# An attention kernel with 64 heads: two score banks read by one exponential of 1024 columns

**Profile.** The page is one execution under the profiler, slowest core; times in us unless marked ns, Lnnn a source line. Parts: engine busy times, 40 slices in busy tenths (PEclk is TensorE's granted clock), DMA queues, the critical chain, the costliest instruction groups (busy, mean ns, idle before and its releaser), DMA issues.

```text
span 2618.4 us, 65233 instructions
## 1 busy us (share of the span) xinstructions
PE 2563.8 (98%) x26424; PEld 704.6 (27%) x26424; DVE 2465.7 (94%) x2416; ACT 2455.2 (94%) x4734; POOL 1012.1 (39%) x1733
## 2 busy tenths in 40 slices
PE   7999999999999999999999999999999999999999
PEld 4552222222222222222222222222222222222223
DVE  6779999999999999999999999999999999999983
ACT  5558999999999999999999999999999999999996
POOL 3113333233323443344344434443444344335442
PEclk9999999999999999999999999999999999999999
DMA  4641101110111111111111111111111111221111
GB/s 150 171 125 34 31 24 35 33 35 22 33 33 44 34 39 46 45 33 41 46 43 34 41 47 43 33 43 47 43 32 43 51 50 41 51 51 47 45 27 48
DMA packets 127301, 124.98 MB, mean 48 GB/s; under 512 B 42812, under 2 KB 109948, under 8 KB 126520
## 3 DMA queue, kind: packets, MB, share of 16 engines
q1 hardware_dynamic: 127000, 120.80, 16.9%
HBM read 85.66 MB, written 34.46 MB: 46 GB/s over the span
## 4 chain that ended last, share of the span: by engine, by line
PE 93%; ACT 4%; DVE 1%; issue 0%; POOL 0%; DMA 0%; SPq 0%; DVEq 0%; POOLq 0%; ACTq 0%
PE ps_o L949 43%; PE ps_s L986 39%; PE ps_s L833 3%; ACT probs L770 3%; PE ps_s L974 2%; PE ps_s L966 2%; ACT o_raw L759 1%; PE ps_m L851 1%; PE ps_m L869 1%; PE ps_s L959 1%; PE ps_s L840 0%; PE ps_s L885 0%; PE ps_s L1046 0%; PE ps_m L808 0%; PE ps_o L808 0%
## 5 line engine op out<-in xcount | busy, mean ns | idle before, releaser
L1249 DVE TENSOR_REDUCE maxes<-ps_m 128x1 f32<-128x1024 f32 x2048 | 2349.2, 1215 | 75.8 <-PE ps_m L869 64.4
L770 ACT ACTIVATE probs<-ps_s 128x512 f32<-128x512 f32 x4096 | 2215.8, 596 | 46.7 <-PE ps_s L986 16.5
L949 PE MATMUL ps_o<-probs,vall 128*17 128x256 f32 x16384 | 1272.4, 385 | 0.0
L986 PE MATMUL ps_s<-qop,kop 50*128 50x512 f16 x4096 | 1247.5, 382 | 18.2 <-ACT probs L770 13.0
L869 PE MATMUL ps_m<-kop,qop 48*128 48x512 f16 x4096 | 1249.2, 383 | 8.2 <-DVE maxes L1249 4.4
L986 PEld LDWEIGHTS ps_s<-qop,kop 50*128 50x128 f16 x4096 | 254.2, 94 | 916.0 <-ACT probs L770 718.7
L949 PEld LDWEIGHTS ps_o<-probs,vall 128*17 128x17 f32 x16384 | 281.2, 95 | 716.3 <-issue 412.6
L619 POOL TENSOR_TENSOR f_sum<-f_sum,f_quant 128x256 f32<-128x256 f32 x64 | 47.4, 740 | 759.6 <-ACT f_quant L782 759.6
L869 PEld LDWEIGHTS ps_m<-kop,qop 48*128 48x128 f16 x4096 | 251.5, 94 | 42.7 <-DVE maxes L1249 30.3
L622 POOL TENSOR_TENSOR f_sum<-f_sum,f_quant 128x256 f32<-128x256 f32 x48 | 35.0, 729 | 295.0 <-ACT f_quant L782 295.0
L833 PE MATMUL ps_s<-a_tail,w_split 128*128 128x512 f16 x384 | 94.4, 383 | 3.9 <-DVE a_tail L1175 2.3
(11 more groups left out here) (156 smaller groups left out, 1304.5 us busy)
## 6 DMA issues: line engine op xcount, KB each, us to landing
qop<-parts SPq DMA_DIRECT2D x384, 64.0 KB, 2.3
kop<-parts SPq DMA_DIRECT2D x384, 64.0 KB, 2.4
parts<-split SPq DMA_DIRECT2D x64, 256.0 KB, 2.2
probs<-x SPq DMA_DIRECT2D x16, 512.0 KB, 4.0
f_x<-x SPq DMA_DIRECT2D x64, 128.0 KB, 2.2
attn<-o_raw SPq DMA_DIRECT2D x252, 32.0 KB, 1.7
a_raw<-attn SPq DMA_DIRECT2D x48, 128.0 KB
a_inv<-inverses SPq DMA_DIRECT2D x96, 64.0 KB
```

The source lines that it names most:

```text
L770: act.activation(probs[:, (KB * g + t) % PROBS, j], score_bank(g, t, j), ACT.Exp, scale=SCALE).then_inc(s_pr, 1)
L949: mm = pe.matmul(ps_o[32 * j:32 * j + VE, cols], value_rows(g, t), probs[:, (KB * g + t) % PROBS, j, cols], start=(t == 0 and half == 0), ...
L986: pe.matmul(score_bank(g, t, j), kop[0:KS, u, t * P:(t + 1) * P], qop[0:KS, u, j * QC:(j + 1) * QC], start=True, stop=True).then_inc(s_sc, 1)
L1249: dve.tensor_reduce(maxes[:, par, tile, p:p + 1], ps_m[:, bank], AX.XY, ALU.max).then_inc(s_mx, 1)
```

**Old kernel.**

| | before |
|---|---|
| median of 3 runs | 2621.56 us (2621.28 to 2621.77) |
| profiled execution | 2620.14 us, span 2618.4 us |
| TensorE busy | 2563.8 us (98%), 26424 matmuls |
| VectorE busy | 2465.7 us (94%) |
| ScalarE busy | 2455.2 us (94%), 4734 instructions |
| GpSimd busy | 1012.1 us (39%) |
| granted TensorE clock, 1200 to 2600 us | 1.00 |

**Computes.**

```python
xn = _layernorm(x)                      # x: [4, 2048, 256] f32, no affine part
# attention, 16 heads of 16, no mask
q, k, v = xn @ w_q.T, xn @ w_k.T, xn @ w_v.T          # each as [B, S, 16, 16]
scores  = jnp.einsum('bqhd,bkhd->bhqk', q, k) * 16 ** -0.5
weights = jax.nn.softmax(scores, axis=-1)             # 64 matrices of 2048 x 2048
attn    = jnp.einsum('bhqk,bkhd->bqhd', weights, v).reshape(B, S, 256) @ w_o.T
# a linear layer on xn and weight, both rounded to MXFP4 by blocks of 32
ffn = jnp.einsum('bsd,od->bso', mxfp4_pseudo_quant(xn, delta_act),
                 mxfp4_pseudo_quant(weight, delta_w.reshape(-1, 1))) + bias
return x + attn + ffn
```

**Modification.** A plan over the ring marks pairs of neighbouring score blocks (`j`, `j + 1`) of one key tile whose banks are `b` and `b + 1` of `ps_s`. Never are two marked pairs next to each other in ScalarE's order, and no pair begins at tile 1, block 1, where another copy has its place. For a marked pair ScalarE waits for both scores, runs one exponential over 128 x 1024 and raises `s_pr` by 2; the other blocks keep their exponential over 512. TensorE's program, its order and its waits on `s_pr` stay as they are.

```diff
+def wide_plan():
+
+    wide, last = set(), True
+    for g in range(NG):
+        for t in range(KB):
+            j = 0
+            while j < NJ:
+                pair = (j + 1 < NJ and (t, j) != (1, 1)
+                        and RING[g, "score", t, j + 1][0] == RING[g, "score", t, j][0] + 1)
+                last = pair and not last
+                if last:
+                    wide.add((g, t, j))
+                j += 2 if last else 1
+    return wide
+
+
+WIDE = wide_plan()
...
-                        act.wait_ge(s_sc, NJ * KB * g + NJ * t + j + 1)
-                        act.activation(probs[:, (KB * g + t) % PROBS, j], score_bank(g, t, j), ACT.Exp,
-                                       scale=SCALE).then_inc(s_pr, 1)
+                        if (g, t, j) in WIDE:
+                            act.wait_ge(s_sc, NJ * KB * g + NJ * t + j + 2)
+                            first = RING[g, "score", t, j][0]
+                            act.activation(probs[:, (KB * g + t) % PROBS, j:j + 2], ps_s[:, first:first + 2], ACT.Exp,
+                                           scale=SCALE).then_inc(s_pr, 2)
+                        elif (g, t, j - 1) not in WIDE:
+                            act.wait_ge(s_sc, NJ * KB * g + NJ * t + j + 1)
+                            act.activation(probs[:, (KB * g + t) % PROBS, j], score_bank(g, t, j), ACT.Exp,
+                                           scale=SCALE).then_inc(s_pr, 1)
```

**Effect.** The kernel now needs 14.3% more time.

| | before | after |
|---|---|---|
| median | 2621.47 us (4 runs) | 2996.89 us (4 runs, 2996.54 to 2997.20) |
| ratio | 1 | 1.143 (95% interval 1.1416 to 1.1444) |
| TensorE busy | 2563.8 us (98%) | 2648.0 us (88%) |
| VectorE busy | 2465.7 us (94%) | 2535.8 us (85%) |
| ScalarE busy | 2455.2 us (94%) | 2404.6 us (80%) |

What follows compares the result with a forecast made beforehand. The prediction took TensorE to bound the heads: 900 pairs x 0.38 us = 340 us, and 2621 + 340 = 2961 us, stated as 2950 since some hides behind copies, 8 times in 10 between 2840 and 3030 us.

Steps and rivals of the forecast that it cites:

- TensorE sets the pace: In the heads, TensorE was taken as the bound, at 0.23, 0.31 and 0.56 us between starts, 1.10 a half tile.
- the saving on ScalarE: On ScalarE, a read of 1024 columns was put at 1.01 us, saving about 0.08 us a pair, off the path.
- the bank comes free too late: In the ring of three banks, score 3 was to start at about 1.71 us, not 1.33, losing 0.38 us.
- both routes: Blocks 0 and 1 delay score 3 by 0.38 us; blocks 1 and 2 cost about the same at the next tile's first score.
- The size of one loss: At each pair, TensorE was to lose 0.38 us waiting for the bank of the pair's first block.
- The count of pairs: 14 pairs a head were counted, 900 in all, as tiles with a small user in the ring sometimes have none.
- its own 11 us: Part of the loss was to hide behind copies that delay TensorE already, taking 2961 us to 2950.
- The other side: ScalarE is the limit and 900 pairs each give back up to 0.12 us: 2515 us; faster by over 0.2%: chance 0.05.

**Why the prediction was right, and what it mis-sized.**

The main cause: a wide exponential holds two of the three score banks until its end, and TensorE, whose instructions run in order and which was the engine without slack, stands in front of the held bank, for 0.46 us at a pair in most key tiles. 907 pairs x 0.46 = 417 us; 42 us less were measured, since in some tiles TensorE has more work in front of that bank, and the kernel went from 2621.47 to 2996.89 us.

**That TensorE sets the pace: right.** The prediction took this from three distances between starts (0.23, 0.31 and 0.56 us, 1.10 in all for half a key tile) and from ScalarE's ability to start exponentials 0.49 us apart when it had to catch up, though it was busy for 94% of the span. With each exponential cut to 256 columns the distance of 1.10 us stayed, ScalarE's busy time fell by 849 us, and the kernel took 2587.62 us, 1.3% less. ScalarE's 94% held overlap of one instruction with the next. The small gain shows that the spare time wasn't whole: some 34 us of the kernel before depend on the length of ScalarE's reads, all of it in the two key tiles of a head that carry a transpose.

**That the saving on ScalarE is worth next to nothing: right.** One instruction over 1024 columns takes 1.02 us and the next starts 0.92 us behind its start, where two of 512 need 2 x 0.49 = 0.98. ScalarE's busy time fell by 51 us in all. What that alone is worth wasn't run; cutting 849 us of it brought 34, so 51 would bring about 2 us by that share, an estimate. The prediction estimated the read at 1.01 us from the step between 256 and 512 columns. From 512 to 1024 columns it grew by 0.427 us, 0.83 ns a column. The Trainium skill, "ScalarE: Activation LUTs", section "Rules for kernel authors", gives the same slope, about 0.83 ns an element, and about 0.3 us for each instruction with its bias as a pointer. The call here gives no bias, and the part that doesn't grow is 0.597 - 0.427 = 0.17 us.

**That the bank comes free too late: right, by both routes.** The prediction put the loss at score 3 of the same tile when blocks 0 and 1 are the pair, and at the next tile's first score when it is blocks 1 and 2. In the tiles without a small user the trace after has these two waits, 0.69 us from score 2 to score 3 in place of 0.23, and 1.03 from the values to the next tile's first score in place of 0.56, and the other steps are those of before. Two cases the prediction didn't lay out: a pair of blocks 2 and 3 (42 of 907) makes the next tile's second score late, and in a tile with a small user of the ring it is score 2 that waits. The Trainium skill, "PSUM — Partial Sum Buffer", section "Summary: rules for kernel authors", has a matmul that runs while PSUM is read target a different bank, or at least a different quadrant, with a semaphore guard by bank. The ring here is built that way, its reads take all 128 partitions, and the trace agrees: score 3 starts 0.06 us after the end of the read that held its bank.

**The size of one loss: 0.38 predicted, 0.46 measured.** This is the term that was mis-sized. The prediction had the wide read start 0.42 us behind the start of score 1 and last 1.01 us. It started 0.48 us behind and lasted 1.02, and the bank was taken 0.06 us after its end. The count of pairs was 900 against 907. So the sum gave 2961 and the statement 2950 us, and the chip took 2997. The second term that was mis-sized pulled the other way, and that the two partly cancel is luck (with a loss of 0.46 us at 907 pairs and its own 11 us it would have said 3027 us): the prediction let 11 us hide behind copies that delay TensorE already, and 42 are missing from 907 x 0.46. Most of the 42 have another reason too. From a tile's score 0 to the next tile's, the growth over the kernel before was 0.47 us in the tiles without a small user, 0.36 with a quantised product, 0.25 with an output product (each puts matmuls between score 1 and the score that waits), and 0.03 in a head's tile 1, where two value products in a row stand there. What is left of a pair is 0.41 us on average.

**What of it is the wide instruction: nothing that can be seen.** With two exponentials of 512 columns that start together behind both scores and release their banks together, score 3 came 0.68 us behind score 2 (0.69 with the wide one, 0.23 before), and both kernels ran 9.17 matmuls a us through the heads. The cost is in the two promises that the merger makes: nothing is read before the second score is there, and nothing is released before the second read ends. Alone, the late start cost 80 us and the late release 151 (one run); together 392 (one run; 376 without the 16 us that the run lost in the last head, at a granted clock of 0.50 to 0.56). Before the change the bank of block 0 came free 0.25 us before it was needed (read from 0.42 to 1.02 us behind score 0, needed at 1.33). The late start delays that release by 0.22 us (from 0.42 to 0.64), which the slack takes, the late release delays it by 0.49, of which 0.24 are paid, and both delay it by 0.71, of which 0.46 are paid. Costs with a slack between them don't add. What the late start cost alone comes from other places: 47 of the 80 us from the 203 pairs of blocks 1 and 2, where 0.24 us were paid at the next tile's second score, and 31 more from tiles with a small user of the ring.

**What of it is TensorE's order: three quarters.** With the 662 pairs of blocks 0 and 1 alone, and with three quarters of VectorE's maxima left out, the kernel took 2882.73 us in the old order and 2684.15 us when a value product was moved into TensorE's wait (one run each): of 263 us over the kernel before, 64 remained. A wide read lasted 1.02 us in both. The first try at this, with VectorE at full work, took 2948.07 us against 2883.87 in the old order, since the move bunched the row products and made TensorE wait 199 us for VectorE's two banks. So in this kernel the move isn't to be had for free; what it gives was shown only with those maxima left out. With VectorE's full work the changed kernel itself shows the same in tile 1 of each head, where two value products in a row already stand in the wait and the tile with such a pair lost 0.03 us in place of 0.47. The 64 us that remained lie in the tiles with a small user: there the moved order lost as much as the old one (0.36 us with a quantised product, 0.25 with an output product), as score 2 still stands in front of the bank of block 0.

**The other side fell.** That ScalarE was the limit and each pair would give back up to 0.12 us (2515 us) is excluded by the kernel whose exponentials take half the columns: 849 us less of ScalarE's time gave 34 us back.

**What to carry to other kernels.**

In this ring of three, 0.25 us of slack came of reads that free one bank at a time, and the merged read used it up and 0.46 us more (a longer ring wasn't tried). Before merging two reads, lay out one period by starts (and each kind of period that carries extra work), and compare the end of the merged read with the start of the writer that needs its first bank. An engine near 100% busy in overlapping records may have slack; how close it starts instructions when it catches up tells its real pace, and there a merger must bring something before it is worth any risk on the engine that has no slack. A wait of an in-order engine can be filled by moving ready work in front of it, but the move shifts other streams too (here the row products), so read the waits of the moved kernel and not its time alone.

**What the runs showed of the hardware that was not expected.**

- A wide read of two banks started 0.47 to 0.48 us behind the start of the score that it waited for; a narrow read that waited for the same second score started 0.41 us behind it. Since two narrow reads last 0.49 + 0.60 = 1.09 us against 1.02, the wide read held its banks no shorter. Why it starts later isn't known.
- In the run with two narrow reads started and released together, the granted clock of TensorE fell to 0.50 (the 1.2 GHz level) in the last head, after the row products had ended and TensorE had waits in every tile. The kernel after had waits of the same length in the same places and kept 1.00 there. The 140 matmuls that the slower clock left undone in 60 us are about the 16 us by which that run was longer. What tipped it isn't known.
